# Graph layer with scatter-add: the row numbers of a round's scatter are written one chunk later in VectorE's program

### What is the reference?

```python
h = jnp.maximum(_layernorm(x, axis=-1), 0.0)
env = 0.5 * (jnp.cos(d * jnp.pi / CUTOFF) + 1.0) * (d < CUTOFF)
rbf = jnp.exp(-0.5 * ((d[:, None] - centers) / (jnp.abs(widths) + EPS_W)) ** 2)
r = _silu((rbf * env[:, None]) @ rbf_w1 + rbf_b1) @ rbf_w2 + rbf_b2
W = _silu(r @ filt_w1 + filt_b1)
W = _silu(W @ filt_w2 + filt_b2) @ filt_w3 + filt_b3
msg = (h[dst] @ node_w + node_b) * W
agg = segment_sum(msg, src, num_segments=N)
out = layernorm(h + agg) * ln_g + ln_b
x = x + out * sigmoid(out @ gate_w + gate_b)
```

### Which lines change?

`targets` is cut in two. Its first part (duplicates, `same`, `is_dup`) stays at the end of step 2s + 1. The second part, the waits for the scatters of round s - 2 and the write of `target`, becomes `place` and is called at the end of step 2s + 2. The same instructions are executed with the same waits.

```diff
@@ def targets(s, n, q) @@
                 ve.wait_ge(cnt_ready, s + 1)
                 ve.wait_ge(dump_ready, s + 1)
                 V.scalar_tensor_tensor(is_dup[:], n_upto[:], 1.5, to_dump[:], ALU.is_gt, ALU.mult).then_inc(dup_ready, 1)
+
+            def place(s, q):
+                sc = src_c[q][:]
                 ve.wait_ge(dup_ready, s + 1)
 
                 for i in range(N_TAB):
                     wait_past(ve, scat[i], (s - 1) * (16 * 8 // N_TAB))
                 V.tensor_tensor(target[q][:], is_dup[:], sc, ALU.add).then_inc(tgt_ready, 1)
@@ def step(t, n, k) @@
                 if k % 2 == 1:
                     s = n * 2 + k // 2
                     if exists(s, N_SUPER):
                         targets(s, n, k // 2)
+                else:
+                    s = n * 2 + k // 2 - 1
+                    if exists(s, N_SUPER):
+                        place(s, (k // 2 + 1) % 2)
```

### What did one profiled run look like?

How to read it: one execution, slowest core, us unless ns; L and a number is a source line. 1 busy time by engine, 2 the same in 40 slices (tenths; PEclk the granted TensorE clock), 3 DMA queues, 4 the chain that set the end, 5 groups by cost and what they waited for, 6 DMA issues and landing times.

```text
span 3020.5 us, 45046 instructions
## 1 busy us (share of the span) xinstructions
PE 2189.1 (72%) x11486; PEld 1751.2 (58%) x11486; DVE 1706.8 (57%) x4601; ACT 1602.0 (53%) x2624; POOL 2246.3 (74%) x1619
## 2 busy tenths in 40 slices
PE   5976787777777777777777777877777777787345
PEld 4665565565556556556655655655665565566334
DVE  5655555556556555555655655555565565556387
ACT  4755565555555555555555655655555555555111
POOL 0287787877787887887877887778877778878744
PEclk9987888888888888888888888888888888888667
DMA  7866556555555555555555555565565565555465
GB/s 249 237 105 122 107 106 125 110 103 123 110 105 122 111 105 121 110 111 117 111 115 112 108 120 113 105 125 110 103 124 109 104 122 111 107 121 97 68 183 164
DMA packets 239018, 364.77 MB, mean 121 GB/s; under 512 B 63664, under 2 KB 165712, under 8 KB 238992
## 3 DMA queue, kind: packets, MB, share of 16 engines
q0 software_dynamic: 153504, 218.99, 42.4%
q1 hardware_dynamic: 80560, 125.26, 14.0%
q10 hardware_dynamic: 4928, 20.22, 1.8%
HBM read 234.68 MB, written 129.64 MB: 121 GB/s over the span
## 4 chain that ended last, share of the span: by engine, by line
issue 43%; POOL 30%; DMA 17%; DVE 3%; POOLq 1%; PE 0%; ACT 0%; ACTq 0%; DVEq 0%; SPq 0%
POOL work L454 17%; DMA agg<-work,target 17%; POOL agg L474 13%; DVE own L1012 1%; POOLq L299 1%; DVE st L823 0%; DVE yy L845 0%; DMA work<-agg 0%; DVE work L1003 0%; DVE yy L847 0%; POOLq L498 0%; POOLq L463 0%; POOLq L487 0%; PE z3a L692 0%; DVE newton L849 0%
## 5 line engine op out<-in xcount | busy, mean ns | idle before, releaser
L474 POOL DMA_INDIRECT agg<-work,target x784 | 1332.7, 1700 | 339.1 <-issue 249.2
L454 POOL DMA_INDIRECT work<-hn_tab,dst_c x784 | 842.7, 1075 | 301.9 <-issue 227.1
L759 PE MATMUL z3a<-a_p,f_p 128*128 128x512 f32 x1176 | 466.1, 547 | 314.0 <-DVE a_p L942 301.9
L600 ACT ACTIVATE stage<-z2a,b_sb 128x512 f32<-128x512 f32 x196 | 134.9, 688 | 961.6 <-DVE a_p L942 860.9
L929 DVE TENSOR_TENSOR target<-is_dup,src_c 128x8 int32<-128x8 f32 x98 | 16.4, 167 | 1061.3 <-DMA agg<-work,target 1061.3
L759 PEld LDWEIGHTS z3a<-a_p,f_p 128*128 128x128 f32 x1176 | 284.8, 254 | 493.3 <-issue 438.6
L942 DVE TENSOR_TENSOR a_p<-stage,a_p 128x512 fp32r<-128x512 f32 x784 | 504.9, 687 | 41.8 <-issue 19.9
L711 PE MATMUL z<-work,w_sb 128*128 128x512 f32 x196 | 155.7, 887 | 368.0 <-DVE work L911 368.0
L776 PE MATMUL wa<-f_p,a_p 128*128 128x256 f32 x2352 | 352.9, 296 | 0.0
L776 PE MATMUL wb<-f_p,a_p 128*128 128x256 f32 x2352 | 351.6, 295 | 0.0
L759 PE MATMUL z3b<-a_p,f_p 128*128 128x512 f32 x1176 | 349.9, 439 | 0.0
(11 more groups left out here) (138 smaller groups left out, 3465.1 us busy)
## 6 DMA issues: line engine op xcount, KB each, us to landing
src_r<-src_rows SPq DMA_DIRECT2D x98, 512.0 KB, 4.8
work<-dist SPq DMA_DIRECT2D x196, 128.0 KB
work<-env_d SPq DMA_DIRECT2D x196, 128.0 KB
work<-hn_tab,dst_c POOLq DMA_INDIRECT x784, 2.9
agg<-work,target POOLq DMA_INDIRECT x784
x_sb<-x SPq DMA_DIRECT2D x10, 640.0 KB, 7.0
agg<-own SPq DMA_DIRECT2D x10, 640.0 KB, 4.6
agg<-own POOLq DMA_DIRECT2D x10, 640.0 KB, 8.7
```

The lines of the kernel that those rows point to most:

```text
L454: pool.indirect_dma_start(out=hn_g[q][j // 2][:, (j % 2) * HID:(j % 2 + 1) * HID], out_offset=None, in_=hn_tab, in_offset=bass.IndirectOff ...
L474: pool.indirect_dma_start(out=agg[i], out_offset=bass.IndirectOffsetOnAxis(ap=target[q][:, j:j + 1], axis=0), in_=summed[q][j // 2][:, (j ...
L600: act.activation(a2[m], z2[m][:], ACT.Silu, bias=b23_sb[:, m:m + 1])
L759: i = nc.tensor.matmul(z3[m][:], f2_p[wi][:, kk, m * P:(m + 1) * P], a2_p[c1][ai][:, kk, :], start=kk + term == 0, stop=kk + term == 3)
```

### How long did it take before?

| | us |
|---|---|
| median of 3 runs | 3017.01 |
| lowest to highest | 3016.41 to 3023.26 |
| span of the profiled execution | 3020.5 |
| busy in it: GpSimd (POOL) | 2246.3 (74%) |
| TensorE (PE) | 2189.1 (72%) |
| VectorE (DVE) | 1706.8 (57%) |
| ScalarE (ACT) | 1602.0 (53%) |
| share of the chain that ended last: issue, POOL, DMA, DVE | 43%, 30%, 17%, 3% |

### What did the forecast say?

GpSimd's indirect DMAs were taken to bound the edge loop: 22.2 us instructions, 4.9 gaps, 0.8 waits, 27.9 us a round. With 0 removed, 0 added and contention slightly lower, 3017 us became 3013 us, range 2982 to 3040.

### What happened to the run time?

Slower: a run takes 0.57% more time than it did.

| | before | after |
|---|---|---|
| median, us | 3016.71 (4 runs, 3014.40 to 3023.26) | 3033.12 (4 runs, 3031.67 to 3039.14) |
| ratio, 95% interval | 1 | 1.0057 (1.0042 to 1.0071) |
| span of the profiled execution, us | 3020.5 | 3030.1 |
| busy: POOL / PE / DVE / ACT, us | 2246.3 / 2189.1 / 1706.8 / 1602.0 | 2284.1 / 2266.2 / 1716.1 / 1600.7 |

The account below looks back on a forecast made before the run.

Parts of the forecast that it names:

- What bounds the kernel: Edge loop: GpSimd's indirect DMAs take 27.9 us a round, 98 rounds 2734 of 3017 us, without sizeable compute-engine waits.
- VectorE's wait only moves: VectorE's 11 us a round before writing row numbers, held by GpSimd's last scatter, moves one step later and stays.
- On the bounding path: 0 removed, 0 added: GpSimd's stream: scatters need the new row numbers only a whole round after the write can happen; net change 0.
- Contention shifts by a few per cent, a little toward faster: GpSimd rounds: distance loads starting about 4 us earlier shift the 235 us of losses by a few per cent, slightly faster.
- 2.4 us of losses a round: GpSimd rounds: slower instructions and late scatters cost about 2.4 us beyond an undisturbed 25.5 us, 235 us in all.
- The strongest way to slower: Earlier distance loads meet scatters closing a round: each second round loses 1 us, about 3066 us; chance of slower 0.22.

### Why was the prediction wrong?

**What bounds the kernel: right.** The prediction said that GpSimd's stream of gathers and scatters sets the length of the edge loop, with no wait for a compute engine. In the traces before and after, the time followed GpSimd's rounds: the change adds 0.28 us to a pair of rounds, 49 pairs are 13.6 us, and 16 us were measured.

**VectorE's wait only moves: right, and of no use.** It said that the 11 us for which VectorE stands ahead of the write move with it. They were 706.0 us in 64 rounds before and 722.1 after.

**"On the bounding path: 0 removed, 0 added": the step that failed.** The sum looked at semaphores only. The wait's end ties VectorE's program to GpSimd's, once a round (722 us in 64 rounds; no other wait of VectorE is above 34 us in them), and the change put other work behind it: the subtractions now fall on other GpSimd instructions. A GpSimd gather or scatter that starts under a VectorE subtraction of two SBUF tensors stands still for the rest of it (the mean rest less 0.13 us, 0.39 us in 295 cases after, is the mean stall, 0.39 us). That made the stalls 2.39 us in place of 1.93 in a round without distance loads (SyncE's eight loads for the filter network, in every second round), and the round 0.46 us longer. In these rounds the idle time of GpSimd is 4.88 us both before and after, so its longer instructions are all that grew. This is the main cause. Four measurements show it:

- With the loop's distance loads cut from 512 columns to 4, so that hardly a scatter lands late, the same change costs 29.5 us (2958.5 to 2988.0) in place of 16.
- With VectorE's program as before the change but the distance loads issued as early as after it (into tiles that nothing reads) the kernel took 3013.6 us. Against it, with the loads in the same place, the moved write costs 19.5 us, all of it in rounds without loads (27.49 to 27.92 us).
- With the distance loads held in the changed kernel until 4.4 us into the round, where they stood before (4.3), the rounds without loads took 27.90 us, 0.45 more than before the change. The kernel took 3053.2 us, a loss of 1.08% (0.85 to 1.31%); 22 us of it are these stalls, and the rest comes from the rounds with loads, as said below.
- With two memsets of 1.02 us in all put behind the write, the stalls in a round without those loads went back from 2.39 to 1.91 us, its length from 27.92 to 27.43, and the kernel to 3015.9 us, though the memsets brought a stall of their own: the round's second gather took 0.54 us more than its floor, against 0.22 without them.

The Trainium skill, "SBUF — State Buffer", section "Who interferes with whom", says that a VectorE instruction with two SBUF inputs contends with a GpSimd instruction that reads SBUF, and that one with at most one SBUF input, outside the modes that use both ports, doesn't. The traces agree for the subtractions (0.34 to 0.39 us of stall) and for the products that take one input from PSUM (0.00 and 0.01 us in 60 and 34 cases). They agree for the duplicates' `scalar_tensor_tensor` with two SBUF inputs as well, once it has been under way for a while: before the change 45 of the 46 GpSimd instructions that start 0.11 us or more behind it are longer by its rest less 0.13 us, while after the change all 174 start within 0.06 us of it, and at most one is longer. The cast into `msg_p`, with one SBUF input, stalls GpSimd too (0.05 and 0.09 us on the mean in 64 and 28 cases); whether it runs in a mode that uses both ports is not shown here.

**"Contention shifts by a few per cent, a little toward faster": wrong in sign.** The prediction had seen 2.4 us of losses a round, slower instructions and late scatters, and called them contention, but did not ask which VectorE operation made them. Stalls of a pair of rounds went from 3.16 to 4.04 us, 28% more, and waits for late scatters from 1.69 to 1.10; together that is 6% toward slower. So "a few per cent" is near the sum of two large terms of opposite sign, neither of which it named, and that the 3033 us measured lie between its 2982 and 3040 is no merit of its account. The table of stalls by operation could have been made from the trace of before alone, and the new order of VectorE's program laid over it.

**The strongest way to slower was the wrong one.** It was that the earlier loads cost each second round 1 us. With the loads early and VectorE's program unchanged the kernel took 3013.6 us, 0.2% less than before. The loads start 3.7 us earlier, as the prediction had it (it said about 4), and in the changed kernel that helps: 3033.1 us with them at 0.6 us, 3053.2 at 4.4 (though 3015.3 at 3.7).

**Why the loss was not larger.** In a round with distance loads one scatter is late, and the next on its table starts 7.3 to 7.6 us after the load of `src_r` is issued, in six kernels whose issue of that load lies anywhere from 5.8 to 9.7 us into the round. Stalls ahead of that point mostly shorten a wait that was there: 0.42 us more stall, 0.59 us less wait, the round 0.19 us shorter. The run with early loads and VectorE's old program parts the two: its wait is 1.70 us, as before the change (1.69), and its round 28.30 us, 0.16 shorter than before. With the moved write as well, 0.58 us more stall meets 0.60 us less wait, and the round is 28.27. So the waits hid the added stalls whole, and the round is shorter by the loads' new place.

The place of the loads is worth more than the stalls. Held in the changed kernel to 3.7 us they gave a round of 27.97 us and a kernel of 3015.3, held to 4.4 us a round of 28.82 and a kernel of 3053.2. Of these 0.85 us the later issue of `src_r` (8.97 and 9.66 us into the round) is 0.69, and the scatter's longer way behind it (7.39 and 7.58 us) 0.19. I had expected 28.4 to 28.5 for the latter. Why that scatter starts 0.1 to 0.3 us later behind `src_r` than in the other kernels stays open.

TensorE was busy 77 us more after the change (2189.1 to 2266.2), and its granted clock was 0.82 to 0.83 of full speed in the loop's stretches, 0.84 before. The chain that ended last passes through TensorE for 17% of the span after the change, and for 0% before. But of GpSimd's waits in 600 to 2400 us, 24 end with a sum from ScalarE, which TensorE's products feed, and none of them is longer than the 0.3 us of its usual gap. So no term of the account needs TensorE.

### What carries over to other kernels?

Where a GpSimd stream of indirect DMAs bounds a loop, look at the spread of its instruction durations, not just at its waits: durations that come as a floor and a floor plus some tenths of a microsecond were stalls under another engine's operations here, and any change to what that engine runs behind a common wait moves them. A change that only reorders an engine off the path can cost half a per cent in this way, and so can a pause on that engine win it back. Account for rounds with and without bulk loads apart, since a wait for a late transfer hides stalls in the one kind and none in the other. Before calling an operation harmless from such a sorted table, look at when in it the other engine's instructions start.

### What did the runs show of the hardware that was not expected?

- The stall ends with the VectorE operation: the longest common one was 0.51 us, under subtractions of 0.63 to 0.69 us that had just begun.
- `scalar_tensor_tensor` on 512 columns with two SBUF inputs stalls GpSimd like `tensor_tensor` does (mean gather 1122 ns in both forms of the changed kernel). The one on 128 columns with an accumulator does too, but only GpSimd instructions that start late enough in it: before the change 45 of the 46 that start 0.11 us or more behind it, after the change at most one of 174, which all start within 0.06 us of it.
- A memset, with no input in SBUF, holds GpSimd as well, as far as the trace with the pause tells: 71 gathers that start under it stand still until the subtraction behind it ends, 0.56 us on the mean, though in the other traces a subtraction that begins only after the gather does not lengthen it.
- More work on an engine made the kernel faster: two memsets a round, 98 rounds, and 17 us less than the changed kernel without them.
